# Order of two TensorE steps in a selective scan: the sum of unit q - 2, and the fill of the bank with C of unit q

## The chip, the core and the metric

One core of one Trainium2 chip runs the whole program. The metric is the device time of one launch in microseconds (us), the median over runs of the same program.

## What is computed

One layer: a selective state space block (Mamba) whose output is added to x, then a mixture of experts (8 experts, 2 for each token) on the normalised result. The change lies in the scan of the first block. Cut to what matters (`b` batch of 4, `e` 512 channels, `n` 16 states, 512 time steps):

```
delta = softplus(dt_proj_w @ dt_lo + dt_proj_b)
A = -exp(A_log)
def step(state, xs):
    d_t, B_t, C_t, u_t = xs
    dA = exp(d_t[..., None] * A)
    state = state * dA + (d_t * u_t)[..., None] * B_t[:, None, :]
    y_t = einsum('ben,bn->be', state, C_t)          # sum over the 16 states n
y = (y + D[None, :, None] * u) * silu(z)            # z: the normalised x
x = x + swapaxes(y, 1, 2)
x = x + moe(layernorm(x))
```

## The kernel before

`mamba_block` cuts the scan into 128 units. Unit q belongs to batch b = q // 32, to half h of the channels (256 channels as 2 x 128 partitions) and to state n = q mod 16. So a batch is 32 units, a half is 16, and a slot s = q mod 32 is the place of a unit in its batch. Every engine runs its own list of instructions in order and meets the others at semaphores. A unit passes through these steps:

- GpSimd, `times_b(q)` (L284): B times delta u into ring buffer q mod 8, issued 4 units ahead (`LEAD`). It waits for `acc_done` of unit q - 8, which had the same buffer.
- ScalarE, `exp_dA(q)` (L368): exp(delta A) into one of 3 PSUM banks.
- VectorE, `scan(q)` (L588): two scans (128 channels each) in place in the ring buffer.
- The product with C, in place. For n in 2, 5, 8, 11, 14 (`POOL_C`) GpSimd does it (`times_c`, L293), after `times_b(q + 4)`; "GpSimd unit" below means such a unit. For the other 11 of each 16, VectorE does it (`times_c`, L594) right after `scan(q + 1)`, and reads C from the single PSUM bank `Cb`.
- TensorE, `fill_c(q)` (L733): a product that puts row n of C into all partitions of `Cb`. It waits for `hc_dve`, that is, until VectorE has used the contents of `Cb` for its last unit. GpSimd units have no fill.
- TensorE, `acc(q)` (L753): 8 transposing matmuls that add the unit to the sum `yT` in PSUM (this is the sum over n). It waits for the product of its unit, `hc_dve` or `hc_pool`. At n = 0 eight matmuls with the diagonal of D (L745) come first, and they wait until VectorE has taken the last half out of `yT` (`drain_y`, L620, at s = 2 and s = 18, after the product of unit q - 1 of that slot). 

Between these, TensorE's slots hold the projections of the next batch and transposes (`ctx_T`, `in_proj`, `x_proj`, `dt_proj`, `zs_T`, `gate_T`, `logits_of`). `LAG` = 2: slot q holds the sum of unit q - 2. In a slot the order is fill, sum, others. In the text fill(q), acc(q), scan(q) and product(q) are these steps.

Of the kernel before, what the change touches and what calls it, by code (L numbers as in the profile page):

```python
# [13 lines left out]
LAG = 2  # L14
# [11 lines left out]
def mamba_block(nc, x, ctx_in, in_proj_w, conv_w, conv_b, x_proj_w, dt_proj_w, dt_proj_b, A_log, D, gate_w,  # L26
# [8 lines left out]
    with ctx:  # L35
# [115 lines left out]
        def ub(b, lo, n):  # L151
            return u[:, b % 2, lo:lo + n]
# [562 lines left out]
        def _(pe):  # L715
# [8 lines left out]
            def fill_c(q):  # L724

                b, h, n = UNIT[q]
                k = USE[f"XP.{b}"]
                if n < 2:
                    pe.wait_ge(freed[k % 2], nth(k))
                if NTH_DVE[q] > 0:  # L730
                    pe.wait_ge(hc_dve, NTH_DVE[q])
                at, rows = DR + DS + n, DR + 2 * DS
                t_.matmul(Cb[:, :], ident[0:rows, at:at + 1].to_broadcast([rows, P]), xdbl[:, b % 2, :], start=True, stop=True).then_inc(C_full, 1)  # L733

            def acc(q):
                b, h, n = UNIT[q]
                if n == 0:
                    pe.wait_ge(diag_ok, 1)
                    if q > 0:
                        pe.wait_ge(y_gated, b * 2 + h)  # L740
                    if b > 0:
                        pe.wait_ge(u_ready, b)
                    for t in range(LB):
                        for e in range(2):
                            t_.matmul(yT[:, t, e * P:(e + 1) * P], ub(b, (2 * h + e) * L + t * P, P), diagD[:, 2 * h + e, :],  # L745
                                      start=(t % 2 == 0 and e == 0), stop=False, skip_group_check=True)
                if q in NTH_POOL:
                    pe.wait_ge(hc_pool, NTH_POOL[q] + 1)
                else:
                    pe.wait_ge(hc_dve, NTH_DVE[q] + 1)  # L750
                for t in range(LB):
                    for e in range(2):
                        last = t_.matmul(yT[:, t, e * P:(e + 1) * P], ring[:, q % RING, e * L + t * P:e * L + (t + 1) * P], ident[:, :],  # L753
                                         start=False, stop=(n == UPH - 1), is_transpose=True, skip_group_check=True)
                last.then_inc(acc_done, 1)

            def ctx_T(b):
                pe.wait_ge(ctx_loaded, (b + 1) * 16)
                for i in range(KB):
                    o, done = use(f"T{i}.{b}")  # L760
                    for t in range(LB):
                        last = t_.transpose(o[:, t * P:(t + 1) * P], ctx_rows[:, t, i * P:(i + 1) * P], ident[:, :])
                    last.then_inc(done, 1)

            def in_proj(b, ebs):
                for i in range(KB):
                    k = USE[f"T{i}.{b}"]
                    pe.wait_ge(freed[k % 2], nth(k))
                for eb in ebs:
                    o, done = (dA[eb - 2], x0_full) if b == 0 and eb > 1 else use(f"X{eb}.{b}")  # L770
                    for i in range(KB):
                        last = t_.matmul(o[:, :], wT[:, i, eb * P:(eb + 1) * P], ctxT[:, i, :], start=(i == 0), stop=(i == KB - 1))
                    last.then_inc(done, 1)

            def x_proj(b):
                o, done = use(f"XP.{b}")
                if b > 0:
                    pe.wait_ge(u_ready, b)
                for eb in range(EB):
                    if b == 0:  # L780
                        pe.wait_ge(u_part, eb + 1)
                    last = t_.matmul(o[0:DR + 2 * DS, :], xpT[:, eb, :], ub(b, eb * L, L), start=(eb == 0), stop=(eb == EB - 1))
                last.then_inc(done, 1)

            def dt_proj(b, i):
                k = USE[f"XP.{b}"]
                pe.wait_ge(freed[k % 2], nth(k))
                for eb in (2 * i, 2 * i + 1):
                    o, done = use(f"DT{eb}.{b}")
                    t_.matmul(o[:, :], dtT[:, eb * P:(eb + 1) * P], xdbl[0:DR, b % 2, :], start=True, stop=True).then_inc(done, 1)  # L790

            def zs_T(b, ts):
                pe.wait_ge(zs_ready, b + 1)
                for t in ts:
                    o, done = use(f"Z{t}.{b}")
                    for i in range(LB):
                        last = t_.transpose(o[:, i * P:(i + 1) * P], zs[:, i * L + t * P:i * L + (t + 1) * P], ident[:, :])
                    last.then_inc(done, 1)

            def gate_T(b, i):  # L800
                pe.wait_ge(xln_done, b * LB + i + 1)
                o, done = use(f"G{i}.{b}")
                for d in range(DI // P):
                    last = t_.transpose(o[:, d * P:(d + 1) * P], xlnb[:, i, d * P:(d + 1) * P], ident[:, :])
                last.then_inc(done, 1)

            def logits_of(b):
                for i in (LB - 2, LB - 1):
                    k = USE[f"G{i}.{b}"]
                    pe.wait_ge(freed[k % 2], nth(k))  # L810
                o, done = use(f"LG.{b}")
                for i in range(LB):
                    for d in range(DI // P):
                        last = t_.matmul(o[:, i * 8:(i + 1) * 8], gT[:, i, d * P:(d + 1) * P], gate[:, d, :], start=(d == 0), stop=(d == DI // P - 1))
                last.then_inc(done, 1)
# [31 lines left out]
            for b in range(NB):  # L847
                nxt, rest = b + 1 < NB, b > 0
                for s in range(UPB):
                    q = b * UPB + s  # L850
                    if q in NTH_DVE:
                        fill_c(q)
                    if q >= LAG:
                        acc(q - LAG)
                    if s == 0 and nxt:
                        ctx_T(b + 1)
                    if s == 3 and rest:
                        zs_T(b, (0, 1))
                    if s == 6 and rest:
                        zs_T(b, (2, 3))  # L860
                    if s == 4 and nxt and not rest:
                        in_proj(b + 1, (0, 1))
                    if s == 8 and nxt and rest:
                        in_proj(b + 1, (0, 1))
                    if s == 9 and not rest:
                        zs_T(b, (0, 1))
                    if s == 11 and not rest:
                        zs_T(b, (2, 3))
                    if s == 12 and nxt:
                        in_proj(b + 1, (2, 3))  # L870
                    if s == 16 and rest:
                        gate_T(b - 1, 0)
                        gate_T(b - 1, 1)
                    if s == 19 and nxt:
                        x_proj(b + 1)
                    if s == 21 and nxt:
                        dt_proj(b + 1, 0)
                    if s == 25 and nxt:
                        dt_proj(b + 1, 1)
                    if s == 28 and rest:  # L880
                        gate_T(b - 1, 2)
                        gate_T(b - 1, 3)
                    if s == 31 and rest:
                        logits_of(b - 1)
# [721 lines left out]
```

## Time and profile before

| | us |
|---|---|
| median of 3 runs | 1293.66 (1292.3 to 1301.21) |
| the profiled execution, whole | 1293.37 |
| its span, first to last instruction | 1290.7 |
| TensorE busy | 1117.9 (87%) |
| VectorE busy | 755.9 (59%) |
| GpSimd busy | 639.3 (50%) |
| ScalarE busy | 524.3 (41%) |

The page's map of busy tenths shows two stages. Up to about 545 us VectorE and GpSimd are near 9 tenths (the scan); after it TensorE is at 9 tenths and the others at 1 to 5 (the experts). PE is TensorE, PEld its weight load, DVE VectorE, ACT ScalarE, POOL GpSimd. PEclk is the granted clock of TensorE: 1.0 is 2.4 GHz, 0.5 is 1.2 GHz. Times in a row are us from the start of the span, and the square bracket at its end is the idle time before the instruction and who ended it. A view may merge neighbouring instructions of a kind: x16 on L753 is two sums.

### The profile page before, as it was taken

The page shows a single profiled execution, that of the slowest core. Times are in us where ns is not written, and L with a number is a line of the kernel's source. Part 1 is how long each engine was busy: PE and PEld are TensorE (multiplying, and loading weights), DVE is VectorE, ACT ScalarE, POOL GpSimd, SP SyncE. Part 2 cuts the span into 40 slices and gives each one's busy share as a digit, 9 for nine tenths or more (in the row PEclk, how much of TensorE's full clock was granted, in tenths as well). Part 3 has the DMA queues.
Part 4 walks back from the last instruction along what each step waited for, and adds up shares of the span by engine and source line. Part 5 has one row for each costly group of instructions (what it writes and reads, how often), then busy time and mean ns, then how long its engine had stood idle before and what let it go on. Part 6 is the DMA issues. An engine that isn't in the chain of part 4 may idle for free.

```text
span 1290.7 us, 19382 instructions
## 1 busy us (share of the span) xinstructions
PE 1117.9 (87%) x4940; PEld 836.3 (65%) x4940; DVE 755.9 (59%) x823; ACT 524.3 (41%) x706; POOL 639.3 (50%) x465
## 2 busy tenths in 40 slices
PE   6677778797788767738999999999999999999994
PEld 2344454465456545637788888888888888888883
DVE  5888999979987989656324343531532534324321
ACT  5955756665566554213223132421422323213210
POOL 0798999999989899304122232221321223212221
PEclk9677888878877767657999999999999999999997
DMA  6432232522432233064214353421531435215310
GB/s 208 142 104 92 84 112 76 174 85 87 129 110 90 82 112 109 0 250 174 99 41 164 106 179 113 165 105 43 179 104 35 171 108 179 105 41 171 106 47 19
DMA packets 65444, 145.08 MB, mean 112 GB/s; under 512 B 8654, under 2 KB 11214, under 8 KB 65408
## 3 DMA queue, kind: packets, MB, share of 16 engines
q1 hardware_dynamic: 56368, 116.34, 26.8%
q0 software_dynamic: 9040, 28.32, 6.7%
q8 instruction: 16, 0.26, 0.1%
q14 instruction: 20, 0.16, 0.0%
HBM read 320.53 MB, written 18.35 MB: 263 GB/s over the span
## 4 chain that ended last, share of the span: by engine, by line
PE 53%; DVE 2%; issue 0%; ACT 0%; POOL 0%; ACTq 0%; DVEq 0%; POOLq 0%
PE hp L1507 11%; PE hp L1506 11%; PE hp L1505 11%; PE yp L1505 5%; PE yp L1507 5%; PE yp L1506 5%; PE tp L1546 2%; PE xp L1499 1%; PE yp L1551 0%; DVE R L1343 0%; DVE S_tok L1339 0%; DVE S_w L1334 0%; DVE S_w L1447 0%; DVE S_w L1445 0%; DVE xT_lo L1402 0%
## 5 line engine op out<-in xcount | busy, mean ns | idle before, releaser
L284 POOL TENSOR_TENSOR ring<-du,bB 128x1024 f32<-128x1024 f32 x128 | 299.9, 2361 | 53.2 <-DVE du L654 36.7
L588 DVE TENSOR_TENSOR_SCAN ring<-dA,ring 128x512 f32<-128x512 f32 x256 | 296.0, 1205 | 15.4 <-ACT dA L368 9.9
L368 ACT ACTIVATE dA<-delta,Acol 128x512 f32<-128x512 f32 x256 | 172.3, 687 | 165.4 <-DVE ring L588 162.7
L1505 PE MATMUL hp<-w_hi,xT_hi 128*128 128x512 f32 x592 | 236.5, 399 | 2.1 <-DVE xT_lo L1402 2.1
L1507 PE MATMUL hp<-w_hi,xT_lo 128*128 128x512 f32 x592 | 236.2, 399 | 0.0
L1506 PE MATMUL hp<-w_lo,xT_hi 128*128 128x512 f32 x592 | 234.1, 396 | 0.0
L753 PEld LDWEIGHTS yT<-ident,ring 128*128 128x128 f32 x1024 | 146.7, 172 | 93.3 <-issue 76.2
L733 PE MATMUL Cb<-xdbl,ident 48*128 48x512 f32 x176 | 125.9, 802 | 91.8 <-DVE ring L594 91.8
L1144 POOL COPY out_index<-out_tab 128x1 uint32 x37 | 6.7, 181 | 356.5 <-DVE work L1409 356.5
L1423 DVE TENSOR_TENSOR work<-hp,work 128x512 f32<-128x512 f32 x74 | 51.1, 690 | 224.3 <-PE hp L1507 221.1
L753 PE MATMUL yT<-ident,ring 128*128 128x128 f32 x1024 | 172.8, 331 | 8.0 <-POOL ring L293 8.0
L1380 DVE TENSOR_TENSOR w_lo<-stage,w_hi 128x2048 fp32r<-128x2048 f32 x48 | 109.0, 2289 | 35.6 <-ACT w_hi L1190 35.4
L1505 PEld LDWEIGHTS hp<-w_hi,xT_hi 128*128 128x128 f32 x592 | 111.7, 189 | 28.0 <-DVE xT_lo L1402 1.8
L1506 PEld LDWEIGHTS hp<-w_lo,xT_hi 128*128 128x128 f32 x592 | 111.7, 189 | 26.9
L1507 PEld LDWEIGHTS hp<-w_hi,xT_lo 128*128 128x128 f32 x592 | 111.5, 188 | 26.1
L1505 PE MATMUL yp<-w_hi,iT_hi 128*128 128x512 f32 x296 | 121.8, 412 | 2.1 <-DVE iT_lo L1434 2.1
L594 DVE TENSOR_TENSOR ring<-Cb,ring 128x1024 f32<-128x1024 f32 x88 | 106.4, 1209 | 24.4 <-PE Cb L733 23.3
L1229 ACT CAST iT_hi<-tp 128x512 fp32r<-128x512 f32 x74 | 39.8, 590 | 194.5 <-PE tp L1546 194.5
L1507 PE MATMUL yp<-w_hi,iT_lo 128*128 128x512 f32 x296 | 117.3, 396 | 0.0
L1506 PE MATMUL yp<-w_lo,iT_hi 128*128 128x512 f32 x296 | 116.7, 394 | 0.0
L1409 DVE SCALAR_TENSOR_TENSOR work<-yp,wtab,work 128x512 f32<-128x512 f32 x37 | 27.8, 751 | 145.0 <-PE yp L1507 145.0
L733 PEld LDWEIGHTS Cb<-xdbl,ident 48*128 48x128 f32 x176 | 32.4, 229 | 122.1 <-DVE ring L594 66.8
(202 smaller groups left out, 1403.4 us busy)
## 6 DMA issues: line engine op xcount, KB each, us to landing
stage<-in_L_ffn_w_kernel_dram SPq DMA_DIRECT2D x160, 1024.0 KB
stage<-in_L_ffn_wo_kernel_dram SPq DMA_DIRECT2D x78, 1024.0 KB
bB<-bcs SPq DMA_DIRECT2D x64, 512.0 KB, 3.6
bC<-bcs SPq DMA_DIRECT2D x40, 256.0 KB, 4.4
xall<-in_x_dram SPq DMA_DIRECT2D x1, 4096.0 KB, 14.1
xln_dram<-xlnb SPq DMA_DIRECT2D x4, 1024.0 KB, 6.8
out_dram<-xall SPq DMA_DIRECT2D x4, 1024.0 KB, 8.9
ctx_rows<-in_ctx_dram SPq DMA_DIRECT2D x4, 512.0 KB, 6.0
```

The source lines that it names most:

```text
L284: g_.tensor_tensor(ring[:, q % RING, :].rearrange("p (e l) -> p e l", e=2), dub(b, h * 2 * L, 2 * L).rearrange("p (e l) -> p e l", e=2), B ...
L368: a_.activation(dA[r % SB][:, :], db(b, eb * L, L), ACT.Exp, scale=Acol[:, eb, n:n + 1]).then_inc(exp_done, 1)
L588: v_.tensor_tensor_scan(o, dA[r % SB][:, :], o, 0.0, ALU.mult, ALU.add).then_inc(scan_done, 1)
L594: v_.tensor_tensor(states, Cb[:, :].unsqueeze(1).to_broadcast([P, 2, L]), states, ALU.mult).then_inc(hc_dve, 1)
L733: t_.matmul(Cb[:, :], ident[0:rows, at:at + 1].to_broadcast([rows, P]), xdbl[:, b % 2, :], start=True, stop=True).then_inc(C_full, 1)
L753: last = t_.matmul(yT[:, t, e * P:(e + 1) * P], ring[:, q % RING, e * L + t * P:e * L + (t + 1) * P], ident[:, :], start=False, stop=(n == ...
L1229: s_.copy(iT_hi[:, 4 * h:4 * h + 4, :], tp[h][:, :].rearrange("p (k t) -> p k t", t=P)).then_inc(i_hi, 1)
L1380: v.tensor_tensor(w_lo[c][:, :, :], stage[c][:, :, :], w_hi[c][:, :, :].bitcast(fp32), ALU.subtract).then_inc(lo_done, 1)
L1423: v.tensor_tensor(inter[:, h, :], hp[2 + h][:, :], gated[:, h, :], ALU.mult).then_inc(inter_done, 1)
L1505: t_.matmul(bank[:, :], a_hi[:, k, :], b_hi[:, b, :], start=(start and k == ks[0]), stop=False)
L1506: t_.matmul(bank[:, :], a_hi[:, k, :], b_lo[:, b, :], start=False, stop=False)
L1507: last = t_.matmul(bank[:, :], a_lo[:, k, :], b_hi[:, b, :], start=False, stop=(stop and k == ks[-1]))
```

## The change

In each slot, `acc(q - LAG)` is now called ahead of `fill_c(q)`. Nothing else differs: the same instructions, waits, buffers and sizes.

```diff
                 for s in range(UPB):
                     q = b * UPB + s
+                    if q >= LAG:
+                        acc(q - LAG)
                     if q in NTH_DVE:
                         fill_c(q)
-                    if q >= LAG:
-                        acc(q - LAG)
                     if s == 0 and nxt:
                         ctx_T(b + 1)
```

TensorE's list at the start of the first half of batch 0, before: fill(4), acc(2) of a GpSimd unit, the four product pairs of `in_proj`, acc(3), fill(6), acc(4).

```order
L733 MATMUL Cb<-xdbl,ident 128x512 [waits hc_dve]
L753 MATMUL yT<-ident,ring 128x128 [waits hc_pool]
L753 MATMUL yT<-ident,ring 128x128 x7
L772 MATMUL pp<-ctxT,wT 128x512 [waits freed1,freed0]
L772 MATMUL pp<-ctxT,wT 128x512
L772 MATMUL pp<-ctxT,wT 128x512 [waits freed0]
L772 MATMUL pp<-ctxT,wT 128x512
L753 MATMUL yT<-ident,ring 128x128 [waits hc_dve]
L753 MATMUL yT<-ident,ring 128x128 x7
L733 MATMUL Cb<-xdbl,ident 128x512 [waits hc_dve]
L753 MATMUL yT<-ident,ring 128x128 [waits hc_dve]
L753 MATMUL yT<-ident,ring 128x128 x7
```

And the same place now: acc(2), fill(4), `in_proj`, acc(3), acc(4), fill(6).

```order
L753 MATMUL yT<-ident,ring 128x128 [waits hc_pool]
L753 MATMUL yT<-ident,ring 128x128 x7
L733 MATMUL Cb<-xdbl,ident 128x512 [waits hc_dve]
L772 MATMUL pp<-ctxT,wT 128x512 [waits freed1,freed0]
L772 MATMUL pp<-ctxT,wT 128x512
L772 MATMUL pp<-ctxT,wT 128x512 [waits freed0]
L772 MATMUL pp<-ctxT,wT 128x512
L753 MATMUL yT<-ident,ring 128x128 [waits hc_dve]
L753 MATMUL yT<-ident,ring 128x128 x7
L753 MATMUL yT<-ident,ring 128x128 [waits hc_dve]
L753 MATMUL yT<-ident,ring 128x128 x7
L733 MATMUL Cb<-xdbl,ident 128x512 [waits hc_dve]
```

The wait on `hc_pool` has moved ahead of the fill of unit 4, and one sum more stands ahead of the fill of unit 6.

TensorE's list at the start of batch 1, before: fill(32), acc(30) of a GpSimd unit, the transposes of the next context, fill(33), acc(31), and the diagonal products of unit 32.

```order
L733 MATMUL Cb<-xdbl,ident 128x512 [waits hc_dve,freed1]
L753 MATMUL yT<-ident,ring 128x128 [waits hc_pool]
L753 MATMUL yT<-ident,ring 128x128 x7
L762 MATMUL pp<-ident,ctx_rows 128x128 [waits freed0,ctx_loaded]
L762 MATMUL pp<-ident,ctx_rows 128x128 x3
L762 MATMUL pp<-ident,ctx_rows 128x128 [waits freed1]
L762 MATMUL pp<-ident,ctx_rows 128x128 x3
L733 MATMUL Cb<-xdbl,ident 128x512 [waits hc_dve,freed1]
L753 MATMUL yT<-ident,ring 128x128 [waits hc_dve]
L753 MATMUL yT<-ident,ring 128x128 x7
L745 MATMUL yT<-diagD,u 128x128 [waits u_ready,y_gated,diag_ok]
```

And the same place now: acc(30), fill(32), the transposes, acc(31), fill(33).

```order
L753 MATMUL yT<-ident,ring 128x128 [waits hc_pool]
L753 MATMUL yT<-ident,ring 128x128 x7
L733 MATMUL Cb<-xdbl,ident 128x512 [waits hc_dve,freed1]
L762 MATMUL pp<-ident,ctx_rows 128x128 [waits freed0,ctx_loaded]
L762 MATMUL pp<-ident,ctx_rows 128x128 x3
L762 MATMUL pp<-ident,ctx_rows 128x128 [waits freed1]
L762 MATMUL pp<-ident,ctx_rows 128x128 x3
L753 MATMUL yT<-ident,ring 128x128 [waits hc_dve]
L753 MATMUL yT<-ident,ring 128x128 x7
L733 MATMUL Cb<-xdbl,ident 128x512 [waits hc_dve,freed1]
L745 MATMUL yT<-diagD,u 128x128 [waits u_ready,y_gated,diag_ok]
```

Here too the fill of unit 32 now stands behind the wait on `hc_pool`, and the fill of unit 33 behind acc(31).

## Rows read from the trace of the kernel before

**Rows 1.** The scan as one stretch: us, busy us (instructions) of PE, PEld, DVE, ACT, POOL, PEclk, DMA share, GB/s

```profile
45.00:545.00 500.00, 391.41 (x1646) 252.96 (x1646) 437.23 (x419) 296.01 (x418) 453.70 (x218) 0.77 0.31 98
```

**Rows 2.** Waits of VectorE from 45 to 545: us in total, times, longest

```profile
DVE ring L594 <- PE Cb L733: 23.3, 17, 2.5
DVE logits L625 <- PE pp L814: 19.1, 3, 7.2
DVE ring L588 <- ACT dA L368: 9.9, 13, 3.1
DVE g L620 <- PE yT L753: 5.1, 4, 3.3
DVE ring L588 <- POOL ring L284: 4.1, 2, 3.5
```

**Rows 3.** Waits of the other engines on both sides of the sums, same stretch

```profile
PEld yT L753 <- POOL ring L293: 17.1, 9, 4.9
POOL ring L284 <- PE yT L753: 16.0, 9, 3.5
```

**Rows 4.** Timelines of PE, DVE and POOL from 53 to 75

```profile
56.63 1.12 PE L733 MATMUL Cb<-xdbl,ident 48*128 48x512 f32 x2 [0.60 <-DVE ring L594]
61.83 1.97 PE L753 MATMUL yT<-ident,ring 128*128 128x128 f32 x8 [4.08 <-POOL ring L293]
63.59 5.59 PE L772 MATMUL pp<-ctxT,wT 128*128 128x512 f32 x8
...
66.40 2.34 DVE L588 TENSOR_TENSOR_SCAN ring<-dA,ring 128x512 f32<-128x512 f32 x2 [3.50 <-POOL ring L284]
71.21 1.23 DVE L594 TENSOR_TENSOR ring<-Cb,ring 128x1024 f32<-128x1024 f32 x1 [2.47 <-PE Cb L733]
...
59.44 2.34 POOL L293 TENSOR_TENSOR ring<-ring,bC 128x1024 f32<-128x1024 f32 x1
```

**Rows 5.** A stretch of 6 us in it, columns as in Rows 1

```profile
61.00:67.00 6.00, 5.17 (x12) 3.11 (x13) 2.50 (x3) 5.87 (x8) 6.00 (x4) 0.50 0.51 174
```

**Rows 6.** Timelines of PE, DVE and POOL from 164 to 177

```profile
167.04 2.04 PE L733 MATMUL Cb<-xdbl,ident 48*128 48x512 f32 x2 [2.32 <-DVE ring L594]
170.10 1.97 PE L753 MATMUL yT<-ident,ring 128*128 128x128 f32 x8 [1.02 <-POOL ring L293]
171.86 1.79 PE L762 MATMUL pp<-ident,ctx_rows 128*128 128x128 f32 x8
173.59 1.12 PE L733 MATMUL Cb<-xdbl,ident 48*128 48x512 f32 x2
...
174.82 1.23 DVE L594 TENSOR_TENSOR ring<-Cb,ring 128x1024 f32<-128x1024 f32 x1 [2.16 <-PE Cb L733]
...
167.69 2.35 POOL L293 TENSOR_TENSOR ring<-ring,bC 128x1024 f32<-128x1024 f32 x1
```

**Rows 7.** Timelines of PE and DVE from 468 to 490, and of POOL

```profile
481.46 2.04 PE L733 MATMUL Cb<-xdbl,ident 48*128 48x512 f32 x2 [2.49 <-DVE ring L594]
...
488.44 1.23 DVE L594 TENSOR_TENSOR ring<-Cb,ring 128x1024 f32<-128x1024 f32 x1 [1.37 <-PE Cb L733]
...
480.14 2.34 POOL L293 TENSOR_TENSOR ring<-ring,bC 128x1024 f32<-128x1024 f32 x1
```

**Rows 8.** Timeline of PEld from 404 to 411

```profile
408.27 2.70 PEld L753 LDWEIGHTS yT<-ident,ring 128*128 128x128 f32 x16 [0.76 <-POOL ring L293]
```

**Rows 9.** Timelines of PE and DVE from 117 to 131, and DVE at two later places

```profile
124.42 1.09 PE L753 MATMUL yT<-ident,ring 128*128 128x128 f32 x8
...
117.65 1.22 DVE L620 TENSOR_TENSOR g<-yT,zsT 128x1024 f32<-128x1024 f32 x1 [0.60 <-PE yT L753]
130.23 1.23 DVE L594 TENSOR_TENSOR ring<-Cb,ring 128x1024 f32<-128x1024 f32 x1 [2.17 <-PE Cb L733]
...
252.00 1.22 DVE L594 TENSOR_TENSOR ring<-Cb,ring 128x1024 f32<-128x1024 f32 x1 [0.88 <-PE Cb L733]
...
496.56 1.23 DVE L594 TENSOR_TENSOR ring<-Cb,ring 128x1024 f32<-128x1024 f32 x1 [1.29 <-PE Cb L733]
```

## The prediction

> **What bounds the kernel now.** I read the stretches first, then the waits, then timelines. The change lies in the scan, 500 us of the span. There VectorE is busy 437.2 us and GpSimd 453.7 [rows 1], so the busier engine is GpSimd. But busy time does not say who makes whom wait. VectorE's idle time in the stretch is 500 - 437.2 = 62.8 us, and the waits that the profile names add up to 23.3 + 19.1 + 9.9 + 5.1 + 4.1 = 61.5 [rows 2]. Of these only 4.1 is put down to GpSimd, both early in batch 0, and the largest term, 23.3 us in 17 times, is VectorE waiting for the bank `Cb` to be filled. GpSimd for its part waits 16.0 us for sums [rows 3]. I conclude that VectorE sets the length of this stage: what makes VectorE wait longer lengthens it, and what relieves GpSimd does not shorten it. The experts' stage behind it only shifts.
>
> **What the change does to each wait.** It adds and removes no instruction. TensorE's list went fill(q), acc(q-2), others, fill(q+1), acc(q-1); it now goes acc(q-2), fill(q), others, acc(q-1), fill(q+1). Two things follow, place by place:
>
> 1. A fill has one more instruction group and one more wait ahead of it. It can come later, never earlier.
> 2. A sum is freed from the fill ahead of it and can come earlier. The others of a slot still have both ahead of them.
>
> What a later fill costs depends on its slack. In steady state fill(q) starts when VectorE ends its last product from the bank, and is needed one scan pair (2.33 us, as [rows 4] shows for x2) later, or two pairs where a GpSimd unit lies between. A fill takes 1.12 us at the high clock and 2.04 at the low one, a sum 1.09 and 1.97 [rows 4, 6, 9]. With two scan pairs, 4.7 us, even the slow sum and the slow fill (4.0 us) fit: no cost. With one pair the sum ahead is that of a GpSimd unit, and all depends on when GpSimd's product ends. If it ends early, the sum runs in TensorE's idle time, and the fill is where it was. If it ends after VectorE's product, the fill waits for GpSimd, which it never did before.
>
> The trace says where this bites: TensorE's sums waited for GpSimd in 9 places for the weight load, 17.1 us [rows 3]. Each of them was behind the fill and cost VectorE nothing, and each is now ahead of it.
>
> **The sum, in order of time.**
>
> a) Unit 2. GpSimd's product ends at 59.44 + 2.34 = 61.78, and acc(2) runs 61.83 to 63.80, while fill(4) had run at 56.63 [rows 4]. Now fill(4) starts at 63.8 and takes 2.04 at the low clock (the granted clock is 0.50 there, 1.2 GHz [rows 5]): 65.8. `in_proj` follows. Before, it took 5.59 us, its first part at the low clock; with that and then acc(3), acc(4) and fill(6) at about 1.1 each it ends at 74.4. If the clock rises where it rose before, `in_proj` is done about 1.3 sooner, and fill(6) ends at 73.3. VectorE began product(6) at 71.21, after 2.47 of waiting. So +2.1 to +3.3. I take 2.3. Part of what product(4) loses is hidden, since VectorE stood idle for 3.50 before its next scans at 66.40 anyway.
>
> b) Unit 30. GpSimd's product ends at 167.69 + 2.35 = 170.04, and acc(30) ends at about 172.0. Fill(32) stood ahead, at 167.04; now it ends at 172.0 + 2.0 = 174.0, the transposes of L762 add 1.79, acc(31) 1.1, fill(33) 1.1: 178.0. If the clock rises as early as before, TensorE is sooner, but VectorE then sets the end: product(32) 174.0 to 175.2, scans to 177.5. Product(33) began at 174.82 [rows 6]. So +2.7 to +3.2, up to +4.6 with a low clock throughout. I take 3.0. After that VectorE lags GpSimd by 3 us more for the rest of the half, so that the GpSimd units in it cost nothing.
>
> c) Unit 110. Fill(112) ran at 481.46, and GpSimd's product ended at 482.48 [rows 7]. Now acc(110) has to come first, and acc(111), 1.1 us, comes ahead of fill(113), which VectorE was already waiting for (1.37). Later by 1.0 + 1.1, less 0.6 by which this half starts sooner (e): +1.6. What the same half loses earlier, at units 99 and 107, goes into a wait of VectorE for ScalarE that is the longest of its kind, 3.1 us [rows 2], and hangs on GpSimd's `rstd_2`, through ScalarE's `xln`.
>
> d) Three smaller places of this kind, where the product of GpSimd ends within 1 us of VectorE's. The clearest is unit 91: the weights of acc(91) waited for GpSimd until 407.5 and the bank was due at 409.3 [rows 8]; acc 1.4 and fill 1.1 from 407.6 on end at 410.2, +0.9. For units 59 and 75 the same gives 0.5 and 0.2. Together 1.6.
>
> e) After each `drain_y` at s = 18 TensorE is one busy chain: diagonal, acc(16), fill(19), acc(17), `x_proj`, fill(20), and VectorE waits for its end. Acc(18) joins it ahead of fill(20): +1.1, by the 1.09 of [rows 9]. VectorE waited there at 130.23 for 2.17 and at 252.00 for 0.88, and batch 2 repeats batch 0; in batch 3 the wait of 1.29 at 496.56 plays that part. Against it, the drain waited 0.60 in three places for a sum that is now ahead of the fill (at 117.65 [rows 9] is the first): two of these go off here, the third is in c. So 4 x 1.1 - 2 x 0.6 = 3.2.
>
> Gained elsewhere on VectorE: nothing. The remaining drain wait (3.3 us, the longest of four [rows 2]) is at the end, where both orders are alike; the 19.1 for the logits ends on products that both orders have at the same place.
>
> Sum: 2.3 + 3.0 + 1.6 + 1.6 + 3.2 = 11.7 us. The profiled execution took 1293.4, so 1305.1; that execution is 0.3 below the median, which I leave out.
>
> **The clock, and a rule of the skill.** The scan's granted clock is 0.77 on average [rows 1]: TensorE falls to 0.5 after idle time and then does a fill in 2.04 instead of 1.12 [rows 4, 6]. The Trainium skill (TensorE: Matmul & The Clock Gate, section "HAM oscillation — how this bites in real kernels") says that short bursts of matmuls with waits between them throttle the clock again and again, and that work should be put together. The change does the opposite: a burst of fill and two sums becomes a lone sum and a shorter burst. By that rule more fills run slow; by the trace, whose share of low clock stays, the sum stands at 11.7.
>
> **The rivals.**
>
> *Colder TensorE* (22 in 100). Lone sums and a stage that is longer with the same work leave the clock lower. Then a) is 3.3, b) 4.6, c) 1.6 + 0.9, d) doubles to 3.2, and the four chains of e) carry their sum at 1.97: 4 x 2.0 - 1.2 = 6.8. Sum 20.4: 1313.8. For it: the rule above, and 2.32 us of idle were enough for a slow fill in [rows 6]. Against: a sum in idle time breaks that idle time in two.
>
> *Slack takes most of it* (18 in 100). GpSimd's products shift relative to VectorE's. After every delay of VectorE GpSimd is further ahead, and c) and d) vanish; of a) only the scans bind (product(4) ends at 67.1, two pairs later it is 71.8: 0.6), and b) is 2.6. With e) at 1.5 that is 4.7: 1298.1.
>
> *GpSimd is the bound* (7 in 100, the other side). Sums come up to one unit earlier, and `times_b` waits for them 16.0 us in 9 places [rows 3]. If VectorE really hangs on GpSimd's lead, those of the waits that do not hang on a drain, about 5 us, and the three drain waits, 1.8, go: 1286.6. It decides if VectorE's scans waited for L284 at many places; the trace has 2, so I give it little.
>
> *No effect beyond the noise* (3 in 100): 1293.4. It would need each late sum to be hidden, against b), which is hard to hide.
>
> **How the numbers follow.** The sum's own case has 50 in 100, 1300 to 1310. The range takes in the second rival and the colder one: 1296 to 1315. A measurement of this kernel tells about 1% from no change, 13 us: below 1280.7 nothing of the above reaches (3 for the unforeseen). Above 1306.6 lie the colder case and about a third of my own, 22 + 17, and 1 for more: 40. The rest, 57, is within 1%.
>
> **What would show it.** In the changed profile VectorE's wait for `Cb` rises from 23.3 to about 35, with single waits of 4 us and more near 60 and 170, which none of the 17 had (longest 2.5). TensorE's wait for GpSimd's products now comes ahead of L733. GpSimd's wait for sums before drains shrinks, but those behind drains grow. VectorE's 0.60 waits at L620 are gone. The experts' stage keeps its 745 us. I am wrong if the wait for `Cb` stays near 23, if VectorE starts to wait for L284, or if the granted clock of the scan leaves 0.77 by more than 0.04.

## The result and the profile after

| | us |
|---|---|
| kernel before, median beside it | 1295.18 (4 runs, 1292.3 to 1301.21) |
| changed kernel, median | 1312.3 (4 runs, 1308.93 to 1313.44) |
| ratio | 1.0122, 95% interval 1.0086 to 1.0158 |
| profiled execution of the changed kernel | 1312.03, span 1310.3 |

The change makes the kernel slower by 1.2%: 15.8 us by the ratio, 17.1 by the medians, 18.7 between the two profiled executions. I had forecast +11.7, with 1305.1 as the time and 1296 to 1315 as the range. The direction held, and so did the main mechanism, a bank filled late because a sum of a GpSimd unit now stands first. The size was a third too small, and the measured time lies nearer to the rival of a colder TensorE (1313.8).

The stretches of the scan and of the experts in the changed kernel, columns as in Rows 1:

```profile
45.00:563.00 518.00, 411.77 (x1645) 264.11 (x1646) 435.37 (x418) 296.32 (x419) 453.22 (x218) 0.73 0.30 95
563.00:1310.30 747.30, 700.23 (x3231) 571.63 (x3229) 291.43 (x353) 198.88 (x244) 178.07 (x238) 0.95 0.34 117
```

VectorE and GpSimd do the same work as in [rows 1] in a longer stretch, so all of the loss is waiting. TensorE's busy time is 20 us longer at a granted clock of 0.73 instead of 0.77. The experts' stage is as long as before within 2 us.

The waits in the same stretch of the changed kernel (engine and line, who was waited for, us in total, times, longest):

```profile
DVE ring L594 <- PE Cb L733: 52.4, 31, 6.4
PEld yT L753 <- POOL ring L293: 50.6, 16, 7.2
PE yT L753 <- POOL ring L293: 36.8, 16, 6.4
POOL ring L284 <- PE yT L753: 21.7, 7, 4.0
POOL ring L293 <- DVE ring L588: 17.6, 9, 5.4
DVE logits L625 <- PE pp L814: 17.5, 3, 5.9
DVE ring L588 <- ACT dA L368: 8.5, 11, 1.5
```

Against [rows 2, 3]: VectorE's wait for the bank went from 23.3 to 52.4 us and from a longest of 2.5 to 6.4. The weight loads' wait for GpSimd's products tripled, from 17.1 to 50.6. VectorE's waits for the logits and for ScalarE are a little shorter. Of its waits for the drain's sum only the last is left, which here lies just behind the stretch, and its wait for GpSimd's `times_b` has nearly gone. Both, from 45 to 565:

```profile
DVE g L620 <- PE yT L753: 3.3, 1, 3.3
DVE ring L588 <- POOL ring L284: 0.6, 2, 0.4
```

GpSimd, which was to be served earlier, waits longer for sums (21.7 instead of 16.0) and much longer for VectorE's scans (17.6; one wait of 2.9 before).

The first place in the changed kernel, PE and then DVE from 53 to 78. To compare with [rows 4], note that the whole program started 0.5 us later here:

```profile
54.83 1.12 PE L733 MATMUL Cb<-xdbl,ident 48*128 48x512 f32 x2
62.32 1.97 PE L753 MATMUL yT<-ident,ring 128*128 128x128 f32 x8 [6.37 <-POOL ring L293]
64.21 2.07 PE L733 MATMUL Cb<-xdbl,ident 48*128 48x512 f32 x2
66.22 5.83 PE L772 MATMUL pp<-ctxT,wT 128*128 128x512 f32 x8
...
66.39 1.23 DVE L594 TENSOR_TENSOR ring<-Cb,ring 128x1024 f32<-128x1024 f32 x1 [6.36 <-PE Cb L733]
67.53 4.56 DVE L588 TENSOR_TENSOR_SCAN ring<-dA,ring 128x512 f32<-128x512 f32 x4
74.95 1.22 DVE L594 TENSOR_TENSOR ring<-Cb,ring 128x1024 f32<-128x1024 f32 x1 [2.85 <-PE Cb L733]
```

TensorE stands idle for 6.37 us before acc(2), with the free bank and nothing else to do, while VectorE waits 6.36 us for that bank. That is the change in one picture. What it adds is less than 6.36, since VectorE no longer waits 3.50 for GpSimd just behind it [rows 4]. The second place, PE from 170 to 186:

```profile
173.75 1.97 PE L753 MATMUL yT<-ident,ring 128*128 128x128 f32 x8 [3.07 <-POOL ring L293]
175.65 2.07 PE L733 MATMUL Cb<-xdbl,ident 48*128 48x512 f32 x2
177.65 1.97 PE L762 MATMUL pp<-ident,ctx_rows 128*128 128x128 f32 x8
179.41 1.92 PE L753 MATMUL yT<-ident,ring 128*128 128x128 f32 x8
181.25 2.07 PE L733 MATMUL Cb<-xdbl,ident 48*128 48x512 f32 x2
185.89 3.75 PE L745 MATMUL yT<-diagD,u 128*128 128x128 f32 x16 [2.56 <-issue]
```

The five groups up to fill(33) are in the order that was forecast, and each ran at the low level of the clock, where the last fill had taken 1.12 [rows 6].

How far VectorE has fallen behind is read from the start of a product in both kernels. These are rows of VectorE in the changed kernel; the fourth has its partner in the row of the kernel before under it, the others in [rows 4, 9, 6, 9, 7, 9]:

```profile
133.91 1.23 DVE L594 TENSOR_TENSOR ring<-Cb,ring 128x1024 f32<-128x1024 f32 x1 [2.17 <-PE Cb L733]
183.43 1.23 DVE L594 TENSOR_TENSOR ring<-Cb,ring 128x1024 f32<-128x1024 f32 x1 [2.14 <-PE Cb L733]
263.64 1.23 DVE L594 TENSOR_TENSOR ring<-Cb,ring 128x1024 f32<-128x1024 f32 x1 [2.17 <-PE Cb L733]
324.95 1.22 DVE L594 TENSOR_TENSOR ring<-Cb,ring 128x1024 f32<-128x1024 f32 x1 [2.29 <-PE Cb L733]
507.08 1.20 DVE L594 TENSOR_TENSOR ring<-Cb,ring 128x1024 f32<-128x1024 f32 x1
516.72 1.23 DVE L594 TENSOR_TENSOR ring<-Cb,ring 128x1024 f32<-128x1024 f32 x1 [2.83 <-PE Cb L733]
```

```profile
309.20 1.20 DVE L594 TENSOR_TENSOR ring<-Cb,ring 128x1024 f32<-128x1024 f32 x1
```

| product of unit | 6 | 20 | 33 | 52 | 67 | 113 | 115 |
|---|---|---|---|---|---|---|---|
| before | 71.21 | 130.23 | 174.82 | 252.00 | 309.20 | 488.44 | 496.56 |
| after | 74.95 | 133.91 | 183.43 | 263.64 | 324.95 | 507.08 | 516.72 |
| behind by | 3.7 | 3.7 | 8.6 | 11.6 | 15.8 | 18.6 | 20.2 |

Every number in the last line holds the late start of 0.5. From one of these products to the next VectorE never catches up, as is to be expected if it sets the length of the stage. Between them it does, by up to 2.2 us at a time. The largest is one instruction of VectorE (L611, near unit 36) that took 3.38 us in the kernel before and 1.20 here; why is open.

### The profile page after: what moved, and what is told of

It is laid out like the page before. It is cut to its first block, busy times and chain, and to the rows that moved or that the text cites. A ratio compares the mean times of both kernels' runs of the same rounds, so it can differ in the third digit from the quotient of the medians.

```text
span 1310.3 us, 19382 instructions
## 1 busy us (share of the span) xinstructions
PE 1140.3 (87%) x4940; PEld 847.6 (65%) x4940; DVE 754.4 (58%) x823; ACT 524.3 (40%) x706; POOL 638.3 (49%) x465
## 4 chain that ended last, share of the span: by engine, by line
PE 52%; DVE 2%; issue 0%; ACT 0%; POOL 0%; ACTq 0%; DVEq 0%; POOLq 0%
PE hp L1506 11%; PE hp L1505 11%; PE hp L1507 10%; PE yp L1505 5%; PE yp L1507 5%; PE yp L1506 5%; PE tp L1546 2%; PE xp L1499 1%; PE yp L1551 0%; DVE R L1343 0%; DVE S_tok L1339 0%; DVE S_w L1334 0%; DVE S_w L1447 0%; DVE S_w L1445 0%; DVE xT_lo L1402 0%
## 5 line engine op out<-in xcount | busy, mean ns | idle before, releaser
L284 POOL TENSOR_TENSOR ring<-du,bB 128x1024 f32<-128x1024 f32 x128 | 298.9, 2355 | 59.3 <-DVE du L654 37.2
L1506 PE MATMUL hp<-w_lo,xT_hi 128*128 128x512 f32 x592 | 236.8, 400 | 0.0
L753 PEld LDWEIGHTS yT<-ident,ring 128*128 128x128 f32 x1024 | 155.4, 180 | 122.9 <-issue 54.1
L1507 PE MATMUL hp<-w_hi,xT_lo 128*128 128x512 f32 x592 | 233.1, 394 | 0.0
L753 PE MATMUL yT<-ident,ring 128*128 128x128 f32 x1024 | 182.2, 342 | 52.0 <-POOL ring L293 36.8
L733 PE MATMUL Cb<-xdbl,ident 48*128 48x512 f32 x176 | 131.4, 835 | 37.8 <-DVE ring L594 37.7
L594 DVE TENSOR_TENSOR ring<-Cb,ring 128x1024 f32<-128x1024 f32 x88 | 106.7, 1213 | 53.2 <-PE Cb L733 52.4
L293 POOL TENSOR_TENSOR ring<-ring,bC 128x1024 f32<-128x1024 f32 x40 | 94.1, 2354 | 17.6 <-DVE ring L588 17.6
```

The source lines that it names most:

```text
L284: g_.tensor_tensor(ring[:, q % RING, :].rearrange("p (e l) -> p e l", e=2), dub(b, h * 2 * L, 2 * L).rearrange("p (e l) -> p e l", e=2), B ...
L293: g_.tensor_tensor(states, states, C, ALU.mult).then_inc(hc_pool, 1)
L594: v_.tensor_tensor(states, Cb[:, :].unsqueeze(1).to_broadcast([P, 2, L]), states, ALU.mult).then_inc(hc_dve, 1)
L1506: t_.matmul(bank[:, :], a_hi[:, k, :], b_lo[:, b, :], start=False, stop=False)
L1507: last = t_.matmul(bank[:, :], a_lo[:, k, :], b_hi[:, b, :], start=False, stop=(stop and k == ks[-1]))
```

## The experiments

Theory A: a fill that stands behind the sum of a GpSimd unit waits for GpSimd's product, and that is the loss. Theory B: the loss comes from more work between a drain and the next fills, at TensorE's low clock. Theory C: GpSimd is helped and VectorE is not touched. Each ratio is to the kernel before on the same chip, with its 95% interval; medians stand beside it.

### Which sums cost: two halves of the change

```diff
+                    first = q - LAG in NTH_POOL      # pool_only;  dve_only: q - LAG in NTH_DVE
+                    if first and q >= LAG:
+                        acc(q - LAG)
                     if q in NTH_DVE:
                         fill_c(q)
-                    if q >= LAG:
+                    if not first and q >= LAG:
                         acc(q - LAG)
```

> Only the sums of GpSimd units (n = 2, 5, 8, 11, 14) go ahead of the fill; the sums of VectorE units stay behind it. Theory A (the loss comes from fills that now wait for GpSimd's products): about +12 to +14 us against the kernel before, that is most of the +17 of the full change, and VectorE's wait for the bank near 45 us. Theory B (the loss comes from more work between drain and fill, at a low clock): +3 to +5. Theory C (GpSimd is helped, VectorE is not): 0.

> Only the sums of units whose product VectorE makes go ahead of the fill; the sums of GpSimd units stay behind it. Theory A: +3 to +5 us, VectorE's wait for the bank near 28, TensorE's wait for GpSimd's products as before. Theory B: +12 or more, since the sum that moves between the drain and fill(19) is of this kind. Theory C: 0 or a small gain.

pool_only: 1309.43, ratio 1.0126 (1.0108 to 1.0144), that is +16 us, more than the 12 to 14 that I had written. dve_only: 1295.41, ratio 1.0007 (0.9984 to 1.0031). The waits of the two, first pool_only:

```profile
DVE ring L594 <- PE Cb L733: 53.1, 31, 6.4
PE yT L753 <- POOL ring L293: 32.0, 17, 5.7
```

and dve_only:

```profile
DVE ring L594 <- PE Cb L733: 34.3, 24, 3.5
PE yT L753 <- POOL ring L293: 7.1, 3, 4.1
```

and TensorE's wait in the kernel before:

```profile
PE yT L753 <- POOL ring L293: 8.0, 3, 4.1
```

The sums of GpSimd units alone give the whole loss; the others, 11 of 16, cost nothing that can be measured. Theory A holds, C falls. dve_only is below both forecasts. They are not free place by place: its VectorE waits 11 us more for the bank and begins its last product 3.5 us later than before, and the wait for the batch's logits, which comes right behind, takes that back.

### Is it the drains?

```diff
+                    first = s % UPH not in (3, 4)    # the rest as above
```

> The full change except in the two slots that follow each drain (n = 3 and 4), where the fill stays first. Theory A: +12, since unit 2 alone of the GpSimd units is spared (about 3 us), and the two drain chains in batches 0 to 3 keep about 2 to 3 of their loss. Theory B: +4 to +6, as the drains carry most of the loss. The fills of n = 4 would be as in the kernel before.

1305.41, ratio 1.0102 (1.0082 to 1.0122): +13 us. Its waits:

```profile
DVE ring L594 <- PE Cb L733: 42.8, 32, 2.8
PE yT L753 <- POOL ring L293: 44.6, 22, 4.8
```

Sparing both slots after each drain saves 2.6 us by the ratios and 6.9 by the medians, out of 15.8 or 17.1. B is not the main cause. The longest wait is back from 6.4 to 2.8, since the slot of unit 4, with the sum of GpSimd unit 2, is a spared one. The places do not add up, though: the spared slots hold about 12 us of the losses that the table further down measures. TensorE's waits for GpSimd have become 22 instead of 16, and behind the drain in batch 1 VectorE still loses 3.1 us, with the fill first.

### The named places alone

```diff
+                    first = q in (4, 29, 32, 61, 77, 93, 109, 112)
```

> The sum goes ahead of the fill in 8 of the 126 slots: those of units 4, 29, 32, 61, 77, 93, 109 and 112, where a GpSimd unit's product ends about when the bank is free or later, and none of them is in the slots behind a drain except unit 4. Theory A: these eight carry most of the loss, +8 to +12 us (the prediction's terms a to d are 8.5). Theory B: +2 to +4, the rest of the full change's +17 being drains and the clock.

1304.66, ratio 1.0064 (1.0032 to 1.0097): +8 by the ratio, +11 by the medians, out of 8 slots in 126. Six of the slots are terms a to d of the prediction, together 8.5. VectorE's waits:

```profile
DVE ring L594 <- PE Cb L733: 36.1, 22, 6.4
```

So a few slots carry about half of the loss. I chose two of the eight, 29 and 109, only after the result: the sum ahead of their fills is that of units 27 and 107, which the prediction had priced at nothing. In this run slot 29 cost nothing and slot 109 2.9 us.

### GpSimd's product earlier

```diff
-                    if q < NU:
-                        times_b(q)
                     if q - LEAD in NTH_POOL:
                         times_c(q - LEAD)
+                    if q < NU:
+                        times_b(q)
```

> The full change, and GpSimd does its product with C ahead of times_b of the unit four later instead of behind it, so that its product ends 2.35 us earlier where the scan is done. Theory A: the stalls near units 4, 29, 32, 61 and 109 shrink by 2 us each, +4 to +9 us against the kernel before instead of +17. Theory B: +14 to +18 as in the full change.

> The same swap on GpSimd in the kernel before, as the control for after_c_first. There the fill does not wait for GpSimd's product, so by both theories the product's time matters little: -1 to +3 us. If GpSimd's order costs by itself (times_b now waits for the scan through the product), it shows here as +4 or more.

In the changed kernel: 1301.1, ratio 1.005 (1.0019 to 1.0081), +6.5 instead of +15.8. In the kernel before: 1290.58, ratio 0.9971 (0.9944 to 0.9998). The same swap is worth 4 us in one and 9 to 11 in the other, so 5 us or more of the loss would be the lateness of GpSimd's product. The three intervals together leave that difference open by about 7 us to either side, so the times alone do not show it; TensorE's wait for these products, halved from 36.8 to 18.7 us, points the same way. The waits of the changed kernel with it:

```profile
PE yT L753 <- POOL ring L293: 18.7, 13, 4.1
DVE ring L594 <- PE Cb L733: 36.1, 23, 4.0
```

The control gained a little more, -3.8, than the -1 to +3 that I had written.

### The sum ahead, one unit later

```diff
-LAG = 2
+LAG = 3     # with the changed order
```

> The full change with LAG = 3 instead of 2: slot q now sums unit q - 3 ahead of the fill. By then GpSimd has ended its product, one unit (3 to 4 us) more than in the full change. Theory A (fills wait for GpSimd's products): the loss of the full change goes, -3 to +3 us against the kernel before, VectorE's wait for the bank back to 20 to 28 us and none over 3 us. Theory B (sum ahead of the fill is costly by itself, through TensorE's work between drain and fill and its low clock): +6 or more.

1293.89, ratio 0.9974 (0.9946 to 1.0001). The order of the change is kept, the loss is gone:

```profile
DVE ring L594 <- PE Cb L733: 26.3, 18, 2.7
PE yT L753 <- POOL ring L293: 4.0, 3, 3.0
```

With this the sum ahead of the fill is that of unit q - 3, and its GpSimd product is nearly always ready: TensorE waits 3 times for one, not 16. It is not the order by itself that costs, but what the first in line waits for. No run had LAG = 3 with the old order, so what the larger LAG is worth by itself is not known.

### The clock

Four matmuls of zeros at the end of the slots n = 4 to 14, in both orders:

```diff
+            def keep_busy():
+                for i in range(4):
+                    t_.matmul(yT[:, 0, 0:P], ident[:, :], zeros[:, :], start=False, stop=False, skip_group_check=True)
...
+                    if 4 <= s % UPH <= 14:
+                        keep_busy()
```

> The kernel before, with four matmuls of zeros (128 columns each, about 1 us) into the sum at the end of each slot with n = 4 to 14, which change no value and keep TensorE busier. It shows what the clock alone is worth: if the granted clock of the scan rises from 0.77 to 0.85 or more and the fills come sooner, -5 to 0 us; if the added 1 us a slot stands in the way of fills, +3 to +8.

> The full change with the same matmuls of zeros. Read as the difference to before_busy. If the price of the change beyond my 11.7 us comes from TensorE's low clock, the difference is 8 to 13 us instead of 17. If the price is in the waits for GpSimd alone, whatever the clock, the difference stays at 15 to 19.

before_busy: 1297.67, ratio 1.002 (0.9992 to 1.0049). after_busy: 1311.3, ratio 1.0126 (1.0059 to 1.0192). The scan in before_busy, and in after_busy:

```profile
45.00:560.00 515.00, 442.26 (x2362) 319.58 (x2363) 443.44 (x434) 300.46 (x426) 454.83 (x218) 0.85 0.29 96
```

```profile
45.00:574.00 529.00, 444.59 (x2362) 316.29 (x2362) 444.73 (x435) 300.58 (x427) 455.75 (x218) 0.85 0.28 94
```

With the granted clock raised to 0.85 in both, the change costs 13.6 us by the medians and 14.2 between the spans, against 17.1 and 19.6 without. That is between the two forecasts, and the interval of after_busy is 0.7% to either side, so how much of the loss hangs on the clock is not settled by it. Nor did the zeros give both kernels the same clock where it counts: of the eight diagonal groups two still ran at the high level in before_busy and none in after_busy. before_busy also shows that a higher average does not help by itself: VectorE's wait for the bank is 33.3 there, not 23.3. That the added work delays fills would explain it, but no run separates this.

### The other direction

```diff
+                    if s % UPH == 2 and q + 1 in NTH_DVE:
+                        fill_c(q + 1)
-                    if q in NTH_DVE:
+                    if q in NTH_DVE and s % UPH != 3:
                         fill_c(q)
                     if q >= LAG:
                         acc(q - LAG)
...
-                    if s == 19 and nxt:              # fill_early_x20 alone
+                    if s == 20 and nxt:
                         x_proj(b + 1)
```

> The other direction, on the kernel before: the fill of n = 3 goes ahead of the diagonal products, into the 1.2 us in which TensorE waits for the drain, and x_proj moves from slot 19 to slot 20, behind fill(20). If VectorE sets the length of the stage by its waits for the bank, the waits of 0.4 and 2.2 us in batches 0 and 2, 0.9 in batch 1 and 1.3 in batch 3 go: -5 to -8 us. If GpSimd is the bound: no change. If later x_proj holds up ScalarE: 0 to +3.

> fill_early_x20 without the move of x_proj. In fill_early_x20 VectorE's wait for ScalarE rose from 9.9 to 23.8 us. If the later x_proj did that, this one keeps the wait near 10 and gains 3 to 5 us. If the gain is eaten by the lower clock (0.73 there against 0.77), it stays at 0.

> Both gains on the kernel before together: the fill of n = 3 ahead of the diagonal products (measured alone at 0.9907) and GpSimd's product ahead of its next times_b (alone at 0.9971). If the two act on different waits they add: 1280 to 1283 us. If GpSimd's order costs the lead that the earlier fills need, no better than fill_early, 1284 or more.

fill_early_x20: 1295.37, ratio 1.0008 (0.9998 to 1.0018), no gain. fill_early, without the move of `x_proj`: 1284.41, ratio 0.9907 (0.9875 to 0.994), 12 us faster, the best of all. VectorE's waits in fill_early_x20:

```profile
DVE ring L588 <- ACT dA L368: 23.8, 15, 6.5
```

and ScalarE's timeline there:

```profile
388.36 0.59 ACT L358 ACTIVATE xdbl<-pp 48x512 f32<-48x512 f32 x1 [10.24 <-PE pp L782]
```

and VectorE's waits in fill_early:

```profile
DVE ring L594 <- PE Cb L733: 20.3, 14, 2.6
DVE ring L588 <- ACT dA L368: 10.2, 12, 4.0
```

The copy of `x_proj`'s result stands in ScalarE's list ahead of the exponentials. With `x_proj` one slot later ScalarE waited 10.24 us for it once, and VectorE then waited for ScalarE. Left where it was, the early fill gains more than I had written (3 to 5 us). In its profile the gain is 7.7 us of span: 3.0 from the wait for the bank and 4.8 from the wait for the logits, which is 14.3 instead of 19.1. fill_early_c_first: 1288.26, ratio 0.9944 (0.9914 to 0.9975): the two gains do not add. The early fill alone had the lower median.

## Why the prediction was right, and where its size was off

*That VectorE's waits set the length.* Right. The waits for the bank grew by 29.1 us. VectorE's waits for ScalarE, the drain, the logits and GpSimd shrank by 1.4, 1.8, 1.6 and 3.5, which leaves 20.8, and the span grew by 19.6. The sign of the loss, and that serving GpSimd earlier brings nothing, followed from this.

*That a fill behind a GpSimd sum waits for it, and others have slack.* Right for the time, by pool_only and dve_only. The rule of one or two scan pairs left out n = 1, whose fill has one pair, too, with a VectorE unit's sum ahead: product(49) waits 1.5 us in dve_only and 0.9 in the kernel before.

*The terms.* Read from the start of VectorE's scans in the two traces, place by place:

| term | forecast | measured |
|---|---|---|
| a, unit 2 | 2.3 | 3.2 |
| b, unit 30 | 3.0 | 1.9 (2.6 at its fills, 0.7 of it got back) |
| c, batch 3, first half | 1.6 | -0.3 |
| d, units 59, 75, 91 | 1.6 | 3.6 (1.9, 0, 1.7) |
| e, chains after drains at s = 18 | 3.2 | 6.4 (0, 3.0, 1.4, 2.0) |
| not forecast: fill(29) behind acc(27) | 0 | 2.4 |
| not forecast: fill(42) behind acc(40) | 0 | 0.7 |
| not forecast: after the drain at s = 2 of batch 2 | 0 | 2.3 |
| sum (rows are rounded) | 11.7 | 20.1 |

A late start of 0.5 and 0.5 more in the experts' stage come on top, 1.5 is got back at the end of the scan, and 20.1 becomes the span's 19.6.

The terms that were mis-sized most are d and e, by 2.0 and 3.2 us, and the two places left out, unit 27 (2.4) and the drain at s = 2 (2.3). The step of the prediction behind most of this is the sentence that the share of the low clock stays. It did not: the granted clock of the scan fell from 0.77 to 0.73, the edge of the 0.04 that I had named as a sign of being wrong, and the places that count are among those that went low.

Units 27, 59 and 91 are one kind: GpSimd's product ends only about 0.4 us behind VectorE's last product from the bank, and what costs is the sum and the fill at the low level in the one scan pair of slack. PE at unit 61 in the changed kernel, and VectorE's product of unit 29:

```profile
291.79 1.44 PE L753 MATMUL yT<-ident,ring 128*128 128x128 f32 x8 [3.44 <-POOL ring L293]
293.16 2.07 PE L733 MATMUL Cb<-xdbl,ident 48*128 48x512 f32 x2
...
166.13 1.23 DVE L594 TENSOR_TENSOR ring<-Cb,ring 128x1024 f32<-128x1024 f32 x1 [2.26 <-PE Cb L733]
```

I had taken 1.4 and 1.1 for such a place; sum and fill took 3.4 together at unit 61 and 4.0 at unit 29. Unit 27 stands in no term.

For the drains, the eight matmuls with the diagonal. In the kernel before and in the changed one, batch 2:

```profile
303.77 2.02 PE L745 MATMUL yT<-diagD,u 128*128 128x128 f32 x16 [1.54 <-issue]
```

```profile
317.16 3.75 PE L745 MATMUL yT<-diagD,u 128*128 128x128 f32 x16 [2.56 <-issue]
320.70 3.09 PE L753 MATMUL yT<-ident,ring 128*128 128x128 f32 x16
```

In the kernel before three of the eight groups ran in 2.02 us; in the changed kernel all eight took 3.4 to 3.8. At two of the three places where the group went from the high to the low level, VectorE lost time behind it (3.0 and 2.3 us), and that is so in the old order, too. For the group after the drain in batch 1, before_c_first, pool_only and dve_only have:

```profile
240.72 3.60 PE L745 MATMUL yT<-diagD,u 128*128 128x128 f32 x16 [1.36 <-issue]
...
253.29 3.75 PE L745 MATMUL yT<-diagD,u 128*128 128x128 f32 x16 [1.36 <-issue]
...
242.07 2.02 PE L745 MATMUL yT<-diagD,u 128*128 128x128 f32 x16 [2.56 <-issue]
```

From scan(51) to scan(54) VectorE lost 2.7 us against the kernel before in the first of them, whose TensorE has the old order, 4.2 in the second, 3.0 in the changed kernel, and 0.5 in the third. So it is in all 14 traces: 2.3 to 4.2 us in the eight in which this group took 3.3 us or more, 0.5 at most in the six in which it took 2.02. In not_after_drain, which keeps the fill first in these slots, it was 3.1. So in batch 1 it was mainly the level of the clock that cost, not the joined sum of term e. In batches 2 and 3 the groups after s = 18 were low before too (3.49 and 3.63), and 1.4 and 2.0 came out where I had 0.5 and 1.1; there the cause is open.

Why the groups went low is open as well. In the changed kernel acc(q - 1) has left the place ahead of the drain, and the idle time before the group is mostly 2.56 us instead of 1.4 to 1.5. But in pool_only that sum is still there, the idle time is 1.4 in most places, and all groups are low; in dve_only it has left, and one group with 2.56 is high. The Trainium skill (TensorE: Matmul & The Clock Gate, "HAM oscillation — how this bites in real kernels") says, of waits for DMA, that such waits between short bursts bring the clock down again each time; the trace agrees in the lower average of 0.73 and in the eight groups of the changed kernel, and not in that one group of dve_only.

The colder rival, at 22 in 100, was nearer in the time, and in a (3.3), d (3.2 against 3.6) and e (6.8 against 6.4). Its b (4.6) is near to what units 29 to 37 lost together, 4.2, but more than half of that is unit 27, which it does not hold: that part is luck. It was too high in c.

*Term c* came out at nothing, by other steps than forecast. (Its own working, 1.0 + 1.1 - 0.6, gives 1.5.) I had written that what unit 107 loses goes into the wait for ScalarE. That wait did shrink, by 1.9 us, but it ends before scan(110), and product(109) waited for its fill behind acc(107) after it:

```profile
494.75 1.23 DVE L594 TENSOR_TENSOR ring<-Cb,ring 128x1024 f32<-128x1024 f32 x1 [2.77 <-PE Cb L733]
```

Against that, fill(113), which I had expected later, was no longer waited for: before, TensorE did fill(112), acc(110), the transposes and fill(113) in 2.04, 1.97, 1.91 and 1.30, mostly at the low level; in the changed kernel the fills took 1.09 each:

```profile
505.07 1.09 PE L733 MATMUL Cb<-xdbl,ident 48*128 48x512 f32 x2 [0.37 <-DVE ring L594]
```

*That GpSimd gets ahead after each delay, so that later places cost less.* Only partly: GpSimd's own list waits for sums of the half that has begun late. By fill(42) its product was 6.0 us late where VectorE was 7.9, 2 us of lead instead of 3, and acc(40) held up the fill.

*The signs.* A wait of 6.4 near 60 us came. Near 170 there was none of 4 us, but three of 2.3, 2.6 and 2.1. The wait for the bank is 52.4, where I had written about 35. The waits of 0.60 at L620 are gone, VectorE's wait for L284 did not grow, and the experts' stage kept its length.

## What to carry to other kernels

Before moving a step ahead of another on an in-order engine, list for each pair what the moved step waits for and when that comes, against when the other is due; a step that may wait for a slow engine belongs behind the one that a fast engine needs. Here 8 slots of 126 decided half of the loss. Price a place that has one scan pair of slack with the clock at its low level too. And if the step must stand first, move it back by one unit: the order was harmless with LAG = 3.

## What was not expected

All eight diagonal groups of TensorE ran at the low level of the clock in the changed kernel (3.4 to 3.8 us, against 2.02 in three of eight before), while the average granted clock of the stage fell only from 0.77 to 0.73. Nor did raising the average to 0.85 with matmuls of zeros bring them back up: in after_busy they still took 3.3 to 3.8 us. The average says little about the level at the few places that matter. And these groups can be low in a kernel that loses nothing in the end: in lag3_sum_first all eight took 3.5 us or more, in before_c_first seven took 3.3 to 3.7.
